# Routed expert tiles of 256 rows instead of 128, with the expert's weights stationary in both layers and read from DRAM for every tile

## The diff under test

A tile has `TS` = 256 rows, of which there are `NT` = 76. The first layer is done with 256 moving columns. In the second layer the weights are stationary and the activations move, so its result comes out with channels on the partitions; DVE copies it to `ygt`, PE turns it back in two transposes, and DVE copies that to `yg`, which GpSimd scatters in two halves. `w_all` and its loading at the start are gone: the weights and the bias of a tile's expert are joined in one DRAM array `re_w` and read by a DMA of 128 partitions x 4112 bytes for every tile, into one of four buffers. The row buffers are half as many and twice as large.

```diff
-    TS = P
+    TS = 2 * P
     NT = (K * N + E * (TS - 1)) // TS
     WE = F + FB + FB * C
-    U = 16
-    R = 8
+    U = 8
+    R = 4
...
-        w_all = sb("w_all", [P, E, WE])
...
-        w_t = w_flat[:, 0:4 * WU].rearrange("p (n w) -> p n w", n=4)
-        xg_t = w_flat[:, 4 * WU:4 * WU + 4 * TS].rearrange("p (n t) -> p n t", n=4)
+        w_t = w_flat[:, 0:4 * WE].rearrange("p (n w) -> p n w", n=4)
+        xg_t = sb("xg_t", [P, 2, TS])
+        ygt = sb("ygt", [P, 2, TS])
...
-        hg_t = sb("hg_t", [P, 4, FB, TS])
+        hg_t = sb("hg_t", [P, 2, FB, TS])
...
-            for e in range(0, E, 4):
-                sp.dma_start(w_all[:, e:e + 4, 0:F], re_w1[e:e + 4].rearrange("e h f -> h e f")).then_inc(w_in, 16)
-                for c in range(FB):
-                    sp.dma_start(w_all[:, e:e + 4, F + FB + c * C:F + FB + (c + 1) * C],
-                                 re_w2[e:e + 4, c * P:(c + 1) * P].rearrange("e p h -> p e h")).then_inc(w_in, 16)
-            sp.dma_start(w_all[:, :, F:F + FB], re_b1).then_inc(w_in, 16)
...
-            for t in range(NT):
+            def rows_of(t):
                 if t >= U:
                     sp.wait_ge(xg_psum, t - U + 1)
-                    sp.wait_ge(yg_out[t % R], 16 * (t // R - 1))
+                    sp.wait_ge(yg_out[t % R], 32 * (t // R - 1))
                 at = sp.value_load(row_u[0:1, t:t + 1], min_val=0, max_val=NULL_AT + (SPARE - 1) * TS)
-                sp.dma_start(xg[:, t % U, :], ordered[bass.ds(at, TS), :]).then_inc(xg_in[t % U], 16)
+                sp.dma_start(xg[:, t % U, :, :], ordered[bass.ds(at, TS), :].rearrange("(p h) c -> p h c", h=2))\
+                  .then_inc(xg_in[t % U], 16)
+
+            def weights_of(t):
+                if t >= 4:
+                    sp.wait_ge(down_psum, t - 3)
+                    sp.wait_ge(up_sb, t - 3)
+                e = sp.value_load(tile_u[0:1, t:t + 1], min_val=0, max_val=E - 1)
+                sp.dma_start(w_t[:, t % 4, :], re_w[bass.ds(e, 1), :, :].rearrange("e p w -> p (e w)"))\
+                  .then_inc(w_t_in[t % 4], 16)
+
+            for t in range(-2, NT):
+                if t + 2 < NT:
+                    rows_of(t + 2)
+                if t >= 0:
+                    weights_of(t)
...
             def save(t):
                 pool.wait_ge(yg_sb, t + 1)
-                pool.indirect_dma_start(results, bass.IndirectOffsetOnAxis(ap=xg_ids[:, t % U, C:C + 1], axis=0),
-                                        yg[:, t % R, :], None).then_inc(yg_out[t % R], 16)
+                for h in range(2):
+                    pool.indirect_dma_start(results, bass.IndirectOffsetOnAxis(ap=xg_ids[:, t % U, h, C:C + 1], axis=0),
+                                            yg[:, t % R, h, :], None).then_inc(yg_out[t % R], 16)
...
                     after(pe, xg_sb, t - 1, NT)
-                    nc.tensor.transpose(ps[:, 6 + q % 2, 0:TS], xg[:, q, 0:C], ident).then_inc(xg_psum, 1)
+                    for h in range(2):
+                        mm = nc.tensor.transpose(ps[:, 6 + q % 2, h * P:(h + 1) * P], xg[:, q, h, 0:C], ident)
+                    mm.then_inc(xg_psum, 1)
                 if has(i + 1):
                     t, q = i + 1, (r + 1) % U
                     pe.wait_ge(xg_sb, t + 1)
-                    pe.wait_ge(w_t_sb, t + 1)
+                    pe.wait_ge(w_t_in[q % 4], rounds(t, q % 4, 4, 1))
...
                     for fb in range(FB):
-                        mm = nc.tensor.matmul(ps[:, 2 + q % 2, fb * TS:(fb + 1) * TS], w_t[:, q % 4, fb * P:(fb + 1) * P],
-                                              xg_t[:, q % 4, :], start=True, stop=True)
+                        mm = nc.tensor.matmul(ps[:, 2 * (q % 2) + fb // 2, fb % 2 * TS:(fb % 2 + 1) * TS],
+                                              w_t[:, q % 4, fb * P:(fb + 1) * P], xg_t[:, q % 2, :], start=True, stop=True)
                     mm.then_inc(up_psum, 1)
+                if has(i - 1):
+                    t, q = i - 1, (r - 1) % U
+                    pe.wait_ge(ygt_sb, t + 1)
+                    after(pe, yg_sb, t, NT)
+                    for h in range(2):
+                        mm = nc.tensor.transpose(ps[:, 5, h * P:(h + 1) * P], ygt[:, q % 2, h * P:(h + 1) * P], ident)
+                    mm.then_inc(turned_psum, 1)
                 if has(i):
                     pe.wait_ge(up_sb, i + 1)
+                    after(pe, ygt_sb, i, NT)
...
-                    after(pe, yg_sb, i - 1, NT)
-                    e = pe.value_load(tile_u[0:1, bass.ds(i, 1)], min_val=0, max_val=E - 1)
                     for fb in range(FB):
                         at = F + FB + fb * C
-                        mm = nc.tensor.matmul(ps[:, 4 + r % 2, 0:C], hg_t[:, r % 4, fb, :], w_all[:, e, at:at + C],
+                        mm = nc.tensor.matmul(ps[:, 4, 0:TS], w_t[:, r % 4, at:at + C], hg_t[:, r % 2, fb, :],
                                               start=(fb == 0), stop=(fb == FB - 1))
...
-            def weights(t, r):
-                e = dve.value_load(tile_u[0:1, bass.ds(t, 1)], min_val=0, max_val=E - 1)
-                after(dve, up_sb, t - 3, NT)
-                v.tensor_copy(w_t[:, r % 4, :], w_all[:, e, 0:WU]).then_inc(w_t_sb, 1)
...
+                    after(dve, up_psum, t - 1, NT)
+                    v.tensor_copy(xg_t[:, q % 2, :], ps[:, 6 + q % 2, 0:TS]).then_inc(xg_sb, 1)
+                if has(i - 1):
+                    t, q = i - 1, (r - 1) % U
+                    dve.wait_ge(turned_psum, t + 1)
+                    if not (isinstance(t, int) and t < R):
+                        dve.wait_ge(yg_out[q % R], rounds(t, q % R, R, 0, 32))
+                    v.tensor_copy(yg[:, q % R, :, :].rearrange("p h c -> p (h c)"), ps[:, 5, 0:TS]).then_inc(yg_sb, 1)
                 if has(i):
                     dve.wait_ge(down_psum, i + 1)
-                    if not (isinstance(i, int) and i < R):
-                        dve.wait_ge(yg_out[r % R], rounds(i, r % R, R, 0))
-                    v.tensor_copy(yg[:, r % R, :], ps[:, 4 + r % 2, 0:C]).then_inc(yg_sb, 1)
+                    after(dve, turned_psum, i - 1, NT)
+                    v.tensor_copy(ygt[:, r % 2, :], ps[:, 4, 0:TS]).then_inc(ygt_sb, 1)
```

More of the change, by code:

```diff
@@ L14 @@
 WIDE = [("wk", 256), ("wqv", 256), ("wo", 128), ("gate", 16), ("ident", 128), ("head_of", 16),
-        ("before", 128), ("every", 128), ("before_e", 256), ("numbers", 136), ("item_no", 128),
+        ("before", 128), ("every", 128), ("before_e", 256), ("numbers", 76), ("item_no", 128),
         ("region_at", 16)]
@@ L32, in count, with build @@
     return n
-def build(nc, xT, tok_w, columns, wide, rows, re_w1, re_w2, se_w1, se_w2, re_b2, se_b2, re_b1, spare, out):
+def build(nc, xT, tok_w, columns, wide, rows, re_w, se_w1, se_w2, re_b2, se_b2, spare, out):
     D, B, T = xT.shape
@@ L42, in build @@
     G = H * HP // P
-    E, _, F = re_w1.shape
+    E, F = re_w.shape[0], se_w1.shape[2]
     SH = se_w1.shape[0]
@@ L62, in build @@
     SPARE = 16
-    WU = F + FB
     FIRST_G = 8
@@ L134, in build @@
         BE = B * E
-        xg = sb("xg", [P, U, C + 1])
-        pick = xg[:, :, :].rearrange("p n c -> p (n c)")[0:S, 0:K * BE].rearrange("s (k b e) -> s k b e", k=K, b=B)
+        xg = sb("xg", [P, U, 2, C + 1])
+        pick = xg[:, :, :, :].rearrange("p n h c -> p (n h c)")[0:S, 0:K * BE].rearrange("s (k b e) -> s k b e", k=K, b=B)
         weighed_pick = w_flat[0:S, 0:K * BE].rearrange("s (k b e) -> s k b e", k=K, b=B)
@@ L177, in build @@
         b2_sb = store[:, 0:CB * C].rearrange("p (n c) -> p n c", n=CB)
-        xg_ids = xg[:, :, :].bitcast(mybir.dt.uint32)
-        yg = pad_v[:, 0:R * C].rearrange("p (n c) -> p n c", n=R)
+        xg_ids = xg[:, :, :, :].bitcast(mybir.dt.uint32)
+        yg = pad_v[:, 0:R * 2 * C].rearrange("p (n h c) -> p n h c", n=R, h=2)
         back = w_flat[0:S, 0:8 * K * C].rearrange("s (n b k c) -> s n b k c", n=4, b=2, k=K)
@@ L312, in build @@
         xg_in = [sem(f"xg_in{n}") for n in range(U)]
-        w_t_sb = sem("w_t_sb")
+        w_t_in = [sem(f"w_t_in{n}") for n in range(4)]
         xg_psum = sem("xg_psum")
@@ L318, in build @@
         down_psum = sem("down_psum")
+        ygt_sb = sem("ygt_sb")
+        turned_psum = sem("turned_psum")
         yg_sb = sem("yg_sb")
@@ L343, in slots_of_tiles, with rounds @@
         def slots_of_tiles(eng, slot):
-            cuts = [U, 3 * U, 6 * U, U + (NT - 2 - U) // U * U]
+            last = U + (NT - 2 - U) // U * U
             for i in range(-2, U):
                 slot(i, i % U)
[L349 to L353, removed]
+            with eng.Fori(U, last - (U - 1), U) as i:
+                for u in range(U):
+                    slot(i + u, u)
+            for i in range(last, NT + 1):
                 slot(i, i % U)
-        def rounds(t, r, of, first):
-            return 16 * (t // of + first) if isinstance(t, int) else t * (16 // of) + (16 * first - 16 // of * r)
```

(31 more changed lines are left out.)

## The program it belongs to

```python
def _L0_ffn_ref(hidden_states, gate_w, re_w1, re_b1, re_w2, re_b2, se_w1, se_b1, se_w2, se_b2):
    # H = 128, F = 512, E = 16 routed experts, SHARED = 2, TOP_K = 4
    def _mlp(x, w1, b1, w2, b2):
        return gelu(x @ w1 + b1) @ w2 + b2
    x = hidden_states.reshape(-1, h)
    gate_probs = softmax(x @ gate_w.T)
    top_v, top_i = top_k(gate_probs, TOP_K)
    top_v = softmax(top_v)
    combine = einsum('tk,tke->te', top_v, one_hot(top_i, E))
    routed = zeros_like(x)
    for e in range(E):
        routed = routed + combine[:, e:e + 1] * _mlp(x, re_w1[e], re_b1[e], re_w2[e], re_b2[e])
    shared = zeros_like(x)
    for j in range(SHARED):
        shared = shared + _mlp(x, se_w1[j], se_b1[j], se_w2[j], se_b2[j])
    return routed + shared / SHARED
```

## Baseline

| | before |
|---|---|
| time, median of 3 runs | 722.15 us (721.83 to 722.87) |
| the profiled execution's own time | 722.25 us |
| its span | 720.4 us |
| granted TensorE clock, mean | 0.914 |
| PE busy | 605.4 us (84%) |
| DVE / ACT / POOL busy | 368.8 / 367.4 / 321.5 us |
| first layer of the routed tiles (L739), PE | 145.9 us busy, 1088 matmul records |
| second layer (L750), PE | 153.1 us busy, 1088 records |
| transposes of the rows (L730), PE | 37.8 us busy, 136 records |
| Gelu (L927), ACT | 155.2 us busy, 544 instructions |
| weight copies (L1240), DVE | 59.9 us busy, 136 instructions |
| DMA | 51.14 MB, mean 71 GB/s |

### Profiler output for the unedited kernel

How to read it: one execution, slowest core, us unless ns; L and a number is a source line. 1 busy time by engine, 2 the same in 40 slices (tenths; PEclk the granted TensorE clock), 3 DMA queues, 4 the chain that set the end, 5 groups by cost and what they waited for, 6 DMA issues and landing times.

```text
span 720.4 us, 17639 instructions
## 1 busy us (share of the span) xinstructions
PE 605.4 (84%) x4722; PEld 497.2 (69%) x4723; DVE 368.8 (51%) x1255; ACT 367.4 (51%) x1178; POOL 321.5 (45%) x372
## 2 busy tenths in 40 slices
PE   3679999999987999950099999999999999999932
PEld 1457777777754678640089999999999999995620
DVE  1636878888866553200034444444444444442997
ACT  2638888888872453410045555555555555554300
POOL 1042222216877787777624444444444444442000
PEclk9659999999995999985579999999999999999975
DMA  8970000001111231111132222222222222213755
GB/s 188 331 223 1 3 3 1 3 2 28 38 46 47 66 72 46 42 47 45 42 75 74 65 64 59 66 58 67 63 59 65 61 64 61 61 34 90 179 153 149
DMA packets 53584, 51.14 MB, mean 71 GB/s; under 512 B 11000, under 2 KB 43097, under 8 KB 53481
## 3 DMA queue, kind: packets, MB, share of 16 engines
q1 hardware_dynamic: 42738, 33.26, 18.2%
q0 software_dynamic: 10496, 16.95, 7.8%
q10 hardware_dynamic: 279, 0.07, 0.1%
HBM read 31.34 MB, written 21.00 MB: 73 GB/s over the span
## 4 chain that ended last, share of the span: by engine, by line
PE 57%; POOL 21%; issue 8%; DVE 8%; DMA 3%; ACT 1%; SPq 1%; DVEq 0%; POOLq 0%; ACTq 0%
PE ps L750 20%; POOL ordered L478 19%; PE ps L739 17%; DVE y_all L1265 6%; PE ps L730 2%; PE ps L645 2%; PE ps L629 2%; PE ps L602 2%; DMA w_flat<-xT 2%; PE ps L664 1%; PE ps L610 1%; PE ps L671 1%; PE ps L591 1%; PE ps L583 1%; PE ps L635 1%
## 5 line engine op out<-in xcount | busy, mean ns | idle before, releaser
L927 ACT ACTIVATE hg_t<-ps,w_flat 128x128 f32<-128x128 f32 x544 | 155.2, 368 | 188.7 <-PE ps L739 185.5
L497 POOL DMA_INDIRECT results<-pad_v,xg x136 | 135.3, 995 | 163.5 <-DVE pad_v L1258 160.7
L750 PE MATMUL ps<-w_all,hg_t 128*128 x1088 | 153.1, 284 | 11.8 <-issue 8.7
L478 POOL DMA_INDIRECT ordered<-store,slot_u x128 | 136.5, 1066 | 40.0 <-issue 30.3
L750 PEld LDWEIGHTS ps<-w_all,hg_t 128*128 128x128 f32 x1088 | 132.6, 192 | 25.5 <-issue 25.0
L739 PE MATMUL ps<-w_flat 128*128 128x128 f32 x1088 | 145.9, 278 | 0.0
L739 PEld LDWEIGHTS ps<-w_flat 128*128 128x128 f32 x1088 | 133.9, 194 | 0.3
L1240 DVE COPY w_flat<-w_all 128x516 f32 x136 | 59.9, 441 | 72.7 <-issue 72.7
L1258 DVE COPY pad_v<-ps 128x128 f32<-128x128 f32 x136 | 39.7, 292 | 93.7 <-PE ps L750 93.5
L730 PE MATMUL ps<-wide_sb,xg 128*128 128x128 f32 x136 | 37.8, 278 | 45.2 <-issue 44.5
L458 POOL TENSOR_SCALAR xln<-y_all,mean,rstd 121x128 f32<-121x128 f32 x32 | 25.4, 794 | 112.2 <-PE ps L652 75.4
(11 more groups left out here) (177 smaller groups left out, 752.2 us busy)
## 6 DMA issues: line engine op xcount, KB each, us to landing
xg<-ordered SPq DMA_DIRECT2D x136, 64.5 KB, 1.8
w_flat<-results SPq DMA_DIRECT2D x16, 484.0 KB
w_all<-re_w SPq DMA_DIRECT2D x4, 1024.0 KB, 8.3
w_all<-re_w SPq DMA_DIRECT2D x16, 256.0 KB, 7.1
results<-pad_v,xg POOLq DMA_INDIRECT x136, 2.3
ordered<-store,slot_u POOLq DMA_INDIRECT x128, 2.6
y<-y_all SPq DMA_DIRECT2D x8, 242.0 KB
w_flat<-xT SPq DMA_DIRECT2D x6, 187.5 KB
```

What stands on the lines that cost most here:

```text
L478: pool.indirect_dma_start(ordered, bass.IndirectOffsetOnAxis(ap=slot_u[:, k, b:b + 1], axis=0), x2_rows[:, b, :], None).then_inc(sorted_in ...
L497: pool.indirect_dma_start(results, bass.IndirectOffsetOnAxis(ap=xg_ids[:, t % U, C:C + 1], axis=0), yg[:, t % R, :], None).then_inc(yg_out ...
L750: mm = nc.tensor.matmul(ps[:, 4 + r % 2, 0:C], hg_t[:, r % 4, fb, :], w_all[:, e, at:at + C], start=(fb == 0), stop=(fb == FB - 1))
L927: g = nc.scalar.activation(hg_t[:, q % 4, fb, :], ps[:, 2 + q % 2, fb * TS:(fb + 1) * TS], ACT.Gelu, bias=w_t[:, q % 4, F + fb:F + fb + 1])
```

## Timing with the edit

Run time went up by 1.4%.

| | before | after |
|---|---|---|
| time, median of 4 runs | 721.99 us (720.98 to 722.87) | 732.68 us (731.30 to 733.53) |
| ratio to before | | 1.014 (95% interval 1.0124 to 1.0156) |
| the profiled execution's own time, its span | 722.25, 720.4 us | 733.53, 731.5 us |
| granted TensorE clock, mean | 0.914 | 0.908 |
| PE busy | 605.4 us | 626.5 us |

The kernel became 10.7 us slower by the two medians (ratio 1.014). Where the time stands can be read from four places of the two traces. Here the windows of the kernel after: window, its length, busy time (and records) of PE, PEld, DVE, ACT, POOL, the granted clock, DMA share, GB/s.

What follows compares the result with a forecast made beforehand. The prediction took TensorE to bound the routed stage. The stage's 14 us more, about +3 us for the first weights, +3 us for the end and 1 us off the opening made +19 us: 741 us, range 729 to 760.

Steps and rivals of the forecast that it cites:

- TensorE's records set the pace: Routed stage: TensorE's records set its length; a 256-column record takes about 0.216 us, a 256-row tile 3.90 us without gaps.
- padding eats what fewer gaps give: Routed stage: 76 tiles of 256 rows equal 152 old ones against 136, so padding offsets the saving from fewer gaps.
- a gap of 0.15 us: Routed stage: idle time expected in each new 256-row tile, raising it from 3.90 to 4.05 us.
- the 308 forecast: Routed stage: 76 tiles at 4.05 us each take 308 us, 14 us more than before.
- the old gap of 0.27 us: Routed stage before: each 128-row tile took 2.16 us against 1.89 us of records, leaving some 0.27 us idle.
- The first weights, +3 us: Start of the routed stage: the first weights are fetched only behind the rows, costing about 3 us.
- The end, +3 us: End of the routed stage: the last result is turned back and stored in two halves, costing about 3 us.
- The opening, -1 us: Start of the kernel: 8.4 MB fewer loads, but the frames are issued ahead of them, so only 1 us gained.
- reading weights from DRAM for each tile would not stall anything: Routed stage: 526 KB of weights every 4 us ask for 130 GB/s on top of 63; no stall expected.
- The way to a faster kernel that was named: Whole kernel: gaps vanish (296 us stage), edges cost nothing, frames arrive some 6 us earlier: 719 us; chance of faster 0.07.

## Review

### Why the prediction was right on the side and high on the size

The main cause of the measured outcome: the routed stage is bound by TensorE, and its length is the number of row slots times the time of a slot. The change put 76 x 256 = 19,456 row slots in place of 136 x 128 = 17,408, 12% more, and took off almost as much by leaving TensorE no gaps between records. The gaps of the kernel before were the register load and the address work ahead of each tile's second layer: with these left out (and the choice of expert with them) it took 688.9 us in place of 722.6. In numbers, from the two traces and the runs:

- More slots: 16 more tiles of 128 rows at the gapless 1.89 us are +30 us. That each tile is paid in full was shown by cutting the changed kernel from 76 to 69 tiles: 27.7 us less, 3.96 us a tile.
- Two transposes more for 256 rows (0.22 us), less 0.1 us because records of 256 columns cost 0.216 and not 2 x 0.111 us: 3.89 in place of 2 x 1.89 = 3.78 us, 76 x 0.11 = +8 us.
- No gaps: the old stage held 293.8 - 136 x 1.89 = 37 us beyond its records, the new one 300.0 - 76 x 3.89 = 4 us (its start at half clock and its last tiles): -32 us, rounded.
- The stage so far: +6 us (300.0 against 293.8). Its start takes 3.7 us more, its end to the end of the kernel 2.5 us more; 1.3 us earlier in the kernel went the other way. Sum +11 us by the spans; 10.7 us by the medians. Of the 2.5 us at the end only about 1 us comes back in the four other runs with the same tail, and the 1.3 us are less than the start of the last scatter moves between runs of the changed kernel and its variants (2.4 us).

Point by point against what was forecast (741 us, 729 to 760, slower with a chance of 0.89; it was 732.7): the time lies in the range and the side is right, but 10.7 us are little more than half of the 19 forecast; with 2% as the least that counts as a change, 1.4% would be "the same", to which the forecast gave 0.04.

- That TensorE's records set the pace, that a 256-column record would take 0.216 us and a tile 3.90 us without gaps: right. The trace after has 1.73 us for eight records and 3.88 to 3.90 us a tile.
- That padding eats what fewer gaps give: right.
- That each new tile would still have a gap of 0.15 us: wrong, and this is the term that was mis-sized. In the steady stage it measured nothing (PE busy 100.00 of 100 us), and over the whole stage 300.0 / 76 - 3.89 = 0.06 us, for the two ends. So the stage came to 300 us in place of the 308 forecast, and these 8 us are the whole error of 8.3 us. The forecast had put only a part of the old gap of 0.27 us down to the register load ahead of the second layer. With that load and the addresses computed from it taken out of the kernel before, it fell from 722.6 to 688.9 us and its tile to 1.89 us: all of the steady gap, 0.25 us, was register work, and no other gap was left to carry over. Nor does a single load show in a tile of 3.9 us: with one of 0.30 us put back into each tile of the changed kernel it took 731.3 us, no more than without.
- The first weights, +3 us: right in kind and size. PE waited 3.1 us for them; with the first four sets fetched before the rows were ready (727.4 us) the wait was gone, and the first product came 3.4 us sooner behind the last scatter.
- The end, +3 us: 2.5 us by the two traces, about 1 us by the other runs. That the sum fits here is in part the luck of one trace. It was not taken apart by a run.
- The opening, -1 us: the frames came 0.3 us earlier (11.41 against 11.69 us), so the loads behind them had hardly held them up. The stage's last scatter came 1.3 us earlier; why is not shown.
- That reading weights from DRAM for each tile would not stall anything: right. With the reads of all tiles but four left out (and the choice of expert with them) the kernel took 731.4 us, ratio to before 1.0139 as with them (1.014), though DMA fell from 206 to 69 GB/s.
- The way to a faster kernel that was named asked for three things at once: no gaps, free edges and earlier frames. The first came in full; start and end still cost 6 us and the frames gave 0.3 us.

So the two sides of the change work against each other, and half of what the good one gained was to be had alone: in tiles of 128 rows, moving the register load to the head of TensorE's slot, the product unchanged, gave 703.8 us against 721.5. The load's place behind the wait for Gelu explains half of the 34 us; for the other half the split between load and address work stays open.

### What to carry to other kernels

Ahead of widening tiles to get rid of gaps, find out what the gaps are. Here they were register work, and taking it out of the 128-row tiles was worth 33.7 us (without the choice of expert, so as a bound), and moving the load 17.7 us, where wider tiles lost 10.7. Look at register loads and address arithmetic in the matrix engine's own queue, above all behind a semaphore wait, since they stand in no busy time. Count the padded work of the new tile size (every group's remainder grows with the tile, and a static bound on tiles makes the worst case the rule) and price it at the time a tile takes without gaps. In this kernel weights with four buffers came from DRAM for each tile at no cost that could be measured; only the first fetch was exposed, and it can be asked for as soon as its address is known.

### What the runs showed of the hardware that was not expected

- A register load on TensorE's sequencer took 0.30 us in tiles of 128 and of 256 rows alike, and behind the wait for Gelu it cost 0.13 us of each 128-row tile by its place alone (17.7 us / 136), with the rest of the register work another 0.12 us; in a 256-row tile the load cost nothing that could be measured.
- Float32 records followed one another every 0.111 us at 128 columns and every 0.216 us at 256, 0.87 and 0.84 ns a column: wider tiles saved 3% of the matmul time.
- 526 KB of weights for every 3.9 us, with rows and results 203 to 206 GB/s in all, did not change the rate of TensorE (515 against 516 records in 100 us with 69 GB/s).
